# First-layer preparation regrouped over the engines, and the first expert block of four layers gathered on the chip

### What is the reference?

```python
h = _rms(x, g_mamba)
x_s, z = jnp.split(h @ w_in, 2, axis=-1)              # 384 + 384
xc = silu(conv_b + sum(xpad[:, k:k+T, :] * conv_w[:, k] for k in range(4)))
params = xc @ w_xproj                                  # 16 + 16 + 1
dt = softplus(log_dt @ w_dt + b_dt)
A_bar = jnp.exp(dt[..., None] * A)
Bu = dt[..., None] * B_coef[:, :, None, :] * xc[..., None]
# scan over time:  hst = Ab * hst + bu ;  y = einsum(hst, c)
y = (y + xc * D_skip) * silu(z)
x = residual + y @ w_out
...
topk_vals, topk_idx = jax.lax.top_k(h_flat @ w_router, TOP_K)
weights = softmax(topk_vals)
ffn = einsum('nef,efd->ned', silu(he @ w1) * (he @ w3), w2)   # per expert
out = sum over the picked experts of weight * (x_flat + ffn)
```

### What was edited?

In the first layer's preparation ScalarE takes the three chunk copies from VectorE; the parameter projection accumulates chunk by chunk in other PSUM banks and waits for the convolved chunks only; the relu of the step size goes from ScalarE to VectorE (add and max); and the log1p correction is subtracted without the division by u, so that the last of three ScalarE passes and its table load go, and with them three VectorE passes per chunk become one that does not depend on the logarithm. Step sizes are finished chunk by chunk. Constants, gate scaling and gate sums move from the first expert stage into the preparation.

In expert stages 0 to 3 block 0 is no longer gathered through DRAM: VectorE builds one-hot slots from the ranks, TensorE multiplies the normed tokens with them (`direct_pe`), and ScalarE moves the result to the block's input. Block 0 runs up and down to its end ahead of the turning of blocks 1 and 2. The turned tokens are copied out between the two passes of the statistics, and the lengths and the places of the dummy products change.

```diff
-WARM_TURN = [16, 16, 16, 16, 16, 16, 16, 16, 16, 16]
-WARM_GATE = [8, 8, 8, 8, 8]
-WARM_FILL = [10, 10, 10, 10, 10]
+WARM_TURN = [16, 5, 28, 28, 5, 28, 16, 5, 28, 5]
+RETURNED = {2: (0, 8), 3: (1, 18), 5: (2, 18), 8: (3, 18)}
+WARM_GATE = [4, 4, 4, 4, 4]
+WARM_FILL = [0, 0, 0, 0, 10]
+DIRECT = 1
+FETCHED = [DIRECT, DIRECT, DIRECT, DIRECT, NT]
...
         def turn_tiles_pe(pe, m, src, ready):
             keep_warm(pe, PH[:, 3, :], WARM_TURN[m])
+            if m in RETURNED:
+                j, n = RETURNED[m]
+                pe.wait_ge(sem("y_back0"), 16 * (j + 1))
+                keep_warm(pe, PH[:, 3, :], n)
...
 # mamba_pe
-            pe.wait_ge(sem("z_moved"), 2)
-            pe.wait_ge(sem("z_moved"), 3)
-            pe.wait_ge(sem("xc_ready"), NC_I)
-            for h in range(2):
-                for c in range(NC_I):
-                    last = pe.matmul(PH[0:33, h, 0:HF], w_xproj[:, c, :], XC[:, c, h * HF:(h + 1) * HF],
+            for c in range(NC_I):
+                pe.wait_ge(sem("xc_ready"), c + 1)
+                for h in range(2):
+                    last = pe.matmul(PY[0:33, h, 0:HF], w_xproj[:, c, :], XC[:, c, h * HF:(h + 1) * HF],
                                      start=(c == 0), stop=(c == NC_I - 1))
...
 # mamba_v
-                v.tensor_copy(XS[:, c, :, 3:]..., halves(c % 2)...).then_inc(sem("xs_moved"), 1)
...
+            constants_v(v)
+            gate_sums_v(v)
...
+            for c in range(NC_I):
+                v.wait_ge(sem("dt_abs"), c + 1)
+                last = v.tensor_scalar(two(DT[:, c, :]), DTP[c], b_dt[:, c:c + 1], 0.0, ALU.add, ALU.max)
...
             for c in range(NC_I):
-                v.wait_ge(sem("sp_inverse"), c + 1)
-                link(v, v.tensor_tensor(two(SP_D[:, c, :]), two(SP_D[:, c, :]), DTP[c], ALU.mult))
-                link(v, v.tensor_tensor(SP_L[:, c, :], SP_L[:, c, :], SP_D[:, c, :], ALU.subtract))
+                last = v.tensor_tensor(DT[:, c, :], DT[:, c, :], SP_D[:, c, :], ALU.subtract)
+            link(v, last)
+
+            def step_size(c):
+                v.wait_ge(sem("sp_ln"), c + 1)
                 v.tensor_tensor(DT[:, c, :], SP_L[:, c, :], DT[:, c, :], ALU.add).then_inc(sem("dt_final"), 1)
+                v.wait_ge(sem("dt_final"), c + 1)
                 v.tensor_tensor(DTX[:, c, :], DT[:, c, :], XC[:, c, :], ALU.mult).then_inc(sem("dtx"), 1)
+
+            step_size(0)
+            step_size(1)
...
 # mamba_act
-                act.activation(two(DT[:, c, :]), DTP[c], ACT.Relu, bias=b_dt[:, c:c + 1])
-            for c in range(NC_I):
-                act.wait_ge(sem("sp_ln"), c + 1)
-                act.activation(DTP[c], two(SP_L[:, c, :]), ACT.Exp, scale=-1.0).then_inc(sem("sp_inverse"), 1)
...
+            if j < 4:
+                link(v, v.scalar_tensor_tensor(rank1[:], pg[:, 0:NT, 0:DIRECT], 1.0, MB[:, :, 0:DIRECT], ALU.add, ALU.mult))
+                for b in range(DIRECT):
+                    for t in range(NT):
+                        v.tensor_scalar(ROW_SLOT[:, b, t, :], iota[:], 1.0, rank1[:, t, b:b + 1], ALU.add, ALU.is_equal)\
+                            .then_inc(sem("row_slots"), 1)
...
+        def direct_pe(pe, j, n, src, b):
+            pe.wait_ge(sem("normed"), NT * (n + 1))
+            for t in range(NT):
+                pe.wait_ge(sem("row_slots"), (j * DIRECT + b) * NT + t + 1)
+                rows = slice(0, ROWS[t])
+                pe.matmul(PY[:, b, 0:P], src[rows, t, 0:P], ROW_SLOT[rows, b, t, :], start=(t == 0), stop=(t == NT - 1),
+                          skip_group_check=True)
+                last = pe.matmul(PY[:, b, P:2 * P], src[rows, t, D2:D], ROW_SLOT[rows, b, t, :], start=False,
+                                 stop=(t == NT - 1), skip_group_check=True)
+            last.then_inc(sem("rows_turned"), 1)
...
 # experts_pe (moe0_pe alike)
-            turn_block_pe(pe, j, 0, 0)
+            for b in range(DIRECT):
+                direct_pe(pe, j, n, src, b)
+            fill_pe(pe, j)
             up_block(pe, j, 0, 0)
+            down_block(pe, j, 0, 0, 2)
             turn_block_pe(pe, j, 1, 1)
-            for b in range(2):
-                step(b, b)
+            turn_block_pe(pe, j, 2, 2)
+            up_block(pe, j, 1, 1)
+            step(1, 1)
...
 # moe0_pe
-            gate_sums_pe(pe)
-            pe.wait_ge(sem("gate_sums_moved"), 1)
...
 # moe0_v, routing_v
-            stats_v(v, src)
+            stats_v(v, src, lambda: turn_v(v, TURN[j]))
             scale_v(v, n, kind, eps, eps2)
-            turn_v(v, TURN[j])
```

More of the change, by code:

```diff
@@ L146, in build @@
         low_part = sb("low_part", [P, NBLK[4]])
+        rank1 = sb("rank1", [P, NT, DIRECT])
         own_row = sb("own_row", [P, 1])
@@ L304, in build @@
         SP_U, a1 = view(a_, [NC_I, N])
-        SP_L, a1 = view(a1, [NC_I, N])
-        SP_E, SP_D = DTX, YT
+        SP_D, a1 = view(a1, [NC_I, N])
+        SP_E, SP_L = DTX, YT
         assert a1 <= ARENA
@@ L375, in build @@
         HID = hT.rearrange("p a n -> p (a n)")[:, 0:BUFS * NCH * P].rearrange("p (s m n) -> p s m n", s=BUFS, m=NCH)
+        ROW_SLOT = hT.rearrange("p a n -> p (a n)")[:, 2 * NCH * P:2 * NCH * P + DIRECT * NT * P]\
+            .rearrange("p (b t n) -> p b t n", b=DIRECT, t=NT)
         HG, d_ = view(d_, [BUFS, FH])
@@ L412, in keep_warm, with stats_v @@
                           skip_group_check=True)
-        def stats_v(v, src):
+        def stats_v(v, src, between=None):
             for t in range(NT):
                 last = v.bn_stats(stats[:, t, :], src[:, t, :])
-            link(v, last)
+            last.then_inc(sem("v_chain"), 1)
+            chain["v"] += 1
+            if between:
+                between()
+            v.wait_ge(sem("v_chain"), chain["v"])
             for t in range(NT):
@@ L593, in mamba_pe @@
             pe.wait_ge(sem("params_moved"), 1)
+            pe.wait_ge(sem("z_moved"), 3)
             for c in range(NC_I):
@@ L599, in mamba_pe @@
                 last.then_inc(sem("dt_ready"), 1)
+            gate_sums_pe(pe)
             def mamba_out(c, tiles):
@@ L609, in mamba_pe @@
             pe.wait_ge(sem("diag_ready"), 1)
+            pe.wait_ge(sem("gate_sums_moved"), 1)
             for c in range(NC_I):
@@ L639, in mamba_v @@
             for c in range(NC_I):
-                v.wait_ge(sem("xz_ready"), c + 1)
-                v.tensor_copy(XS[:, c, :, 3:].rearrange("p (h b) t -> p h b t", h=2),
-                              halves(c % 2).rearrange("p h (b t) -> p h b t", t=T)).then_inc(sem("xs_moved"), 1)
                 v.wait_ge(sem("xs_moved"), c + 1)
@@ L656, in mamba_v @@
             v.wait_ge(sem("params_ready"), 1)
-            v.tensor_copy(two(PAR), halves(0, 33)).then_inc(sem("params_moved"), 1)
+            v.tensor_copy(two(PAR), PY[0:33, 0:2, 0:HF]).then_inc(sem("params_moved"), 1)
+            constants_v(v)
+            gate_sums_v(v)
             v.wait_ge(sem("a_exp"), 1)
@@ L662, in mamba_v @@
             for c in range(NC_I):
-                v.wait_ge(sem("sp_exp"), c + 1)
-                v.tensor_scalar(SP_U[:, c, :], SP_E[:, c, :], 1.0, None, ALU.add).then_inc(sem("sp_u"), 1)
-            for c in range(NC_I):
-                v.wait_ge(sem("sp_u"), c + 1)
-                last = v.scalar_tensor_tensor(SP_D[:, c, :], SP_U[:, c, :], -1.0, SP_E[:, c, :], ALU.add, ALU.subtract)
-            link(v, last)
-            for c in range(NC_I):
-                v.wait_ge(sem("sp_inverse"), c + 1)
-                link(v, v.tensor_tensor(two(SP_D[:, c, :]), two(SP_D[:, c, :]), DTP[c], ALU.mult))
-                link(v, v.tensor_tensor(SP_L[:, c, :], SP_L[:, c, :], SP_D[:, c, :], ALU.subtract))
-                v.tensor_tensor(DT[:, c, :], SP_L[:, c, :], DT[:, c, :], ALU.add).then_inc(sem("dt_final"), 1)
-            v.wait_ge(sem("dt_final"), NC_I)
+                v.wait_ge(sem("dt_abs"), c + 1)
+                last = v.tensor_scalar(two(DT[:, c, :]), DTP[c], b_dt[:, c:c + 1], 0.0, ALU.add, ALU.max)
+            link(v, last)
             for k in range(2):
@@ L679, in mamba_v @@
             for c in range(NC_I):
+                v.wait_ge(sem("sp_exp"), c + 1)
+                v.tensor_scalar(SP_U[:, c, :], SP_E[:, c, :], 1.0, None, ALU.add).then_inc(sem("sp_u"), 1)
+            v.wait_ge(sem("sp_u"), NC_I)
+            for c in range(NC_I):
+                last = v.scalar_tensor_tensor(SP_D[:, c, :], SP_U[:, c, :], -1.0, SP_E[:, c, :], ALU.add, ALU.subtract)
+            link(v, last)
+            for c in range(NC_I):
+                last = v.tensor_tensor(DT[:, c, :], DT[:, c, :], SP_D[:, c, :], ALU.subtract)
+            link(v, last)
+            def step_size(c):
+                v.wait_ge(sem("sp_ln"), c + 1)
+                v.tensor_tensor(DT[:, c, :], SP_L[:, c, :], DT[:, c, :], ALU.add).then_inc(sem("dt_final"), 1)
+                v.wait_ge(sem("dt_final"), c + 1)
                 v.tensor_tensor(DTX[:, c, :], DT[:, c, :], XC[:, c, :], ALU.mult).then_inc(sem("dtx"), 1)
```

(106 more changed lines are left out.)

### What does the profiler show before the change?

The page is one execution under the profiler, slowest core; times in us unless marked ns, Lnnn a source line. Parts: engine busy times, 40 slices in busy tenths (PEclk is TensorE's granted clock), DMA queues, the critical chain, the costliest instruction groups (busy, mean ns, idle before and its releaser), DMA issues.

```text
span 1078.5 us, 15765 instructions
## 1 busy us (share of the span) xinstructions
PE 892.9 (83%) x5536; PEld 698.2 (65%) x5562; DVE 525.9 (49%) x1588; ACT 255.9 (24%) x561; POOL 342.7 (32%) x319
## 2 busy tenths in 40 slices
PE   6736768799997799689699969889799579789992
PEld 5523445589996599547489956766599457546662
DVE  2649997533333422253622227663322348477774
ACT  0253331111111233132011102122111033234441
POOL 0009884212311243140144422000343100037872
PEclk9766898699998799865699998898899869889997
DMA  7371002547754488200547710530487100707852
GB/s 221 67 295 68 1 1 88 228 152 278 273 205 169 155 294 300 92 1 1 195 152 273 268 60 1 119 132 24 136 289 271 37 1 1 290 13 251 288 168 72
DMA packets 39683, 159.90 MB, mean 148 GB/s; under 512 B 13743, under 2 KB 18478, under 8 KB 29512
## 3 DMA queue, kind: packets, MB, share of 16 engines
q1 hardware_dynamic: 29672, 148.04, 39.4%
q0 software_dynamic: 9952, 11.13, 3.3%
HBM read 150.82 MB, written 18.64 MB: 157 GB/s over the span
## 4 chain that ended last, share of the span: by engine, by line
PE 66%; DVE 13%; DMA 6%; POOL 6%; ACT 5%; issue 3%; SPq 1%; DVEq 0%; POOLq 0%; ACTq 0%
PE PY L1147 14%; PE PH L1130 11%; PE PH L1135 7%; PE PH L411 4%; PE PH L1416 4%; POOL arena L762 3%; PE PY L1594 2%; PE PH L1836 2%; DMA arena<-moe_outputs 2%; PE PY L1616 2%; POOL arena L768 2%; DVE X L1086 2%; PE PH L1425 2%; ACT arena L1500 1%; DVE arena L690 1%
## 5 line engine op out<-in xcount | busy, mean ns | idle before, releaser
L1147 PE MATMUL PY<-arena,hT 128*128 128x192 f32 x1050 | 195.5, 334 | 2.8 <-DVE hT L1446 2.6
L1147 PEld LDWEIGHTS PY<-arena,hT 128*128 128x128 f32 x1050 | 168.1, 189 | 24.3 <-issue 16.1
L1056 POOL DMA_INDIRECT moe_outputs<-out_rows,rows_of_blk x99 | 100.9, 1019 | 233.5 <-DVE out_rows L1164 176.6
L1130 PE MATMUL PH<-XGT,arena 128*128 128x128 f32 x1056 | 136.6, 280 | 9.5 <-DVE XGT L1122 4.0
L1130 PEld LDWEIGHTS PH<-XGT,arena 128*128 128x128 f32 x1056 | 126.7, 194 | 14.0 <-issue 12.1
L1048 POOL DMA_INDIRECT XIN<-moe_inputs,rows_of_blk x99 | 101.5, 1025 | 94.9 <-DVE rows_of_blk L983 49.8
L461 POOL TENSOR_TENSOR rstd<-var_eps,minus_half 128x5 f32<-128x5 f32 x13 | 15.4, 1188 | 283.9 <-DVE var_eps L427 158.5
L1164 DVE COPY out_rows<-PY 128x192 f32<-128x192 f32 x54 | 19.3, 358 | 142.8 <-PE PY L1147 142.8
L411 PE MATMUL PH<-ones_b 128*128 128x512 bf16 x268 | 84.1, 464 | 2.4 <-issue 1.4
L762 POOL TENSOR_TENSOR arena<-arena 128x592 f32<-128x592 f32 x48 | 68.9, 1468 | 51.6 <-DVE arena L680 51.0
L1135 PE MATMUL PH<-XGT,arena 64*128 64x128 f32 x1056 | 83.3, 291 | 0.0
(11 more groups left out here) (299 smaller groups left out, 1382.7 us busy)
## 6 DMA issues: line engine op xcount, KB each, us to landing
arena<-in_m_w SPq DMA_DIRECT2D x37, 1152.0 KB, 5.2
arena<-in_m_w SPq DMA_DIRECT2D x17, 1729.0 KB, 7.5
arena<-in_m_w SPq DMA_DIRECT2D x29, 771.0 KB, 5.1
arena<-in_m_w SPq DMA_DIRECT2D x17, 1251.0 KB, 8.0
arena<-bc_rows SPq DMA_DIRECT2D x8, 1184.0 KB, 14.9
arena<-moe_outputs SPq DMA_DIRECT2D x10, 480.0 KB, 4.2
arena<-in_patches SPq DMA_DIRECT2D x3, 640.0 KB, 6.6
moe_outputs<-zeros POOLq DMA_DIRECT2D x1, 1920.0 KB, 15.0
```

Source lines behind the costliest of these rows:

```text
L1056: p.indirect_dma_start(out=YD, out_offset=bass.IndirectOffsetOnAxis(rows_of_blk[:, b:b + 1], 0), in_=out_rows[:, s, :], in_offset=None, bo ...
L1130: pe.matmul(PH[:, banks[i], q * P:(q + 1) * P], up_weight(j, s, pair, i, q), XGT[:, s, 0, :], start=(q == 0), stop=False, skip_group_check ...
L1147: last = pe.matmul(PY[:, s % 2, 0:D], HID[:, s, m, :], down_weight(j, w, m), start=(m == 0), stop=(m == CHUNKS[j] - 1))
```

### How fast was the old version?

| | |
|---|---|
| median of 3 runs | 1069.92 us (1068.48 to 1081.53) |
| profiled execution, its time / span | 1080.3 us / 1078.5 us |
| TensorE / weight loads busy | 83% / 65% of the span |
| VectorE / ScalarE / GpSimd busy | 49% / 24% / 32% |
| chain that ended last, by engine | PE 66%, DVE 13%, DMA 6%, POOL 6%, ACT 5%, issue 3% |
| granted TensorE clock, preparation (22 to 81 us) | 0.70 |
| granted clock, entry of expert stage 1 (345 to 366 us) / its blocks (366 to 457 us) | 0.57 / 0.97 |

### Faster or slower?

The edit saved 2.8% of the run time.

The changed kernel takes 1042.47 us (median of 4 runs, 1040.34 to 1044.12) against 1069.99 us, a ratio of 0.9719 with a 95% interval of [0.9649, 0.9789]: 27.5 us by the medians. (The means of all runs have this ratio; the two medians alone would give 0.974.) Of all runs of this document one was slow, 1070.81 us of the kernel with the new preparation alone; that kernel's ratio leaves it out, its median does not.

What follows compares the result with a forecast made beforehand. TensorE limits the expert loops, left alone; the change acts on serial waits in the Mamba preparation and expert stage entries. 6 + 8 + 15 + 1 = 30 us, from 1069.9 to 1040 us, between 1028 and 1053.

Steps and rivals of the forecast that it cites:

- Preparation, forecast 6 us: Mamba preparation: fewer serial passes, a table load and the relus gone, less added VectorE work, take 6 us off the path.
- the nine VectorE passes of the log1p correction: Preparation, ahead of GpSimd's first product: nine passes of 0.78 us and one product span 7.9 us; two passes (1.6 us) stay.
- Stage 0, forecast 8 us: Entry of expert stage 0: block 0 starts right behind the table, where 8.9 us lay before the first up product; 8 us.
- 1.80 us of gate-sum products: Expert stage 0, between table and first up product: gate sums counted at 1.80 us of the 8.9 us there.
- The forecast's 1 us for the one-hot slots: Expert stage 0: the one-hot slots cost about 1 us back, estimated as five short VectorE passes.
- Stages 1 to 3, forecast 5 us each: Expert stages 1 to 3: block 0 during the gather, earlier turn copies and shorter dummies, less slots; 15 us in all.
- block 0 fills the wait for the gather: Stages 1 to 3: block 0's up and down (down 2.15 us) run while the gather, 2.39 us behind its issue, is under way.
- the earlier turn copies: Expert stages 1 to 3: copying turned tokens earlier counts towards the 5 us each, with no size of its own.
- the shorter dummies: Expert stages: shorter dummies stop delaying stage 0's count (1.35 us), count towards stages 1 to 3, and give stage 4 1 us.
- Stage 4, forecast 1 us: Expert stage 4: it has shorter dummies only, taken as 1 us.
- The feared loss: Stage entries: fewer dummies lower the clock; two blocks at half clock in four stages lose 36 us, ending at 1076 us.

### Why the time was forecast nearly right, and which steps were wrong

1042.47 us were measured where 1040 was forecast. That the total held was in part luck: by the traces the forecast set 16.5 us too little for the preparation, stage 0 and two attentions and 11.0 us too much for stages 1 to 4.

**The main cause.** The work of the engines stayed the same (TensorE was busy for 892.9 us before and 890.4 after); two groups of serial waits went. The new preparation alone, put into the old kernel, lowered its time by 1.9% (ratio 0.9806, about 21 us), and the new stages alone, with the old preparation, by 1.8% (0.9821, about 19 us). In the stages the gain comes from two edits that need each other: the first expert block is taken on the chip, and the dummy products have new numbers and places, none of them between table and first block. With the first block gathered through DRAM again the changed kernel lost 1.3% (14 us), with all dummies put back 1.6% (17 us).

**Preparation, forecast 6 us.** It went from 48.2 and 42.7 us (two traces with the old one) to 34.0 us (mean of four: 34.8, 32.8, 33.2, 35.2), 11.5 us. The term that was priced, the nine VectorE passes of the log1p correction and what stands ahead of them, was right in size: from the end of the input products to GpSimd's first product 27.1 us became 21.4. With only the division back it took 24.0, so about half of this hangs on the division; the rest is put down to the new order of the other passes, which no run changed alone. What failed is the step that left the input products out: they went from 20.5 and 16.2 us to 12.2 (13.9 in one trace). TensorE had waited 1.60 us for VectorE to copy the last chunk out of its bank, and ran partly at half clock; with the copies alone put back on VectorE the products took 16.8 us, with the same 1.60 us wait. The time of that kernel (ratio 0.9731) can't be told from the changed kernel's 0.9719, so this price is one of traces only.

**Stage 0, forecast 8 us.** It came to 10.8: 148.3 us became 137.5 (mean of 138.5, 136.9 and 137.0). 5.6 of them are the gate sums and constants that moved into the preparation (the old stages behind the new preparation took 142.7 us), where the forecast had counted 1.80 us of gate-sum products. 2.9 us of this lay between table and first up product; most of the rest is that the first up products then ran at full clock, 1.58 us in place of 2.90. The forecast's 1 us for the one-hot slots was right in size: 1.2 to 1.4 us more from the count to the table (3.7 us became 4.9 to 5.1 by the timeline).

**Stages 1 to 3, forecast 5 us each.** This step was wrong. They gave 0.8, 2.2 and 2.9 us (111.2 to 110.4, 117.4 to 115.2, and 211.6 to 208.6 with the attention ahead of stage 3, means of the four traces with the new stages). In the last of these stretches the attention up to its output projection became 1.7 us longer (88.1 to 89.8), and what lies behind it, stage 3 included, 4.6 us shorter (123.5 to 118.9). The reasoning saw that block 0 fills the wait for the gather, but not that its up product, activation and down product form a chain with nothing beside it. From the end of the table to the point at which block 0 was through and block 1 was up, stage 1 took 13.6 us before and 12.9 to 15.4 after, no clear gain: a ScalarE table load of 1.28 us stood on the chain, and the down product took 3.7 to 4.2 us in place of 2.2 behind 3.17 us in which TensorE stood still. Stage 2 went from 14.4 to between 11.8 and 11.9 us, its first up products at half clock (2.90 us); stage 3, with neither, from 14.0 to between 9.3 and 9.4, as forecast. The slots were not what cost too much: here too they lengthened the way from count to table by 1.2 to 1.4 us only. Nor did the earlier turn copies give much: from the end of stage 0 to the end of stage 1's count 21.2 us became 19.1, but 20.6 with all dummies put back.

The forecast also took the shorter dummies for a gain by themselves. (Their number hardly changed, 250 before and 256 after by the lists in the diff: there are fewer ahead of the counts and none behind the table in stages 0 to 3, and more ahead of the turn of stage 1 and of three attentions.) The sum of stages 0 to 3 (with the third attention) in us, all with the new preparation, says otherwise:

```
                      old dummies   new dummies
block 0 gathered         581.4         586.0
block 0 on the chip      582.2         572.0
```

(The lower right is the mean of three traces, the others are one trace each; the upper left also has the turned tokens copied after the statistics. The whole times agree that either edit without the other lies above the upper left, and only both together below it: 0.9806 of the kernel before in the upper left, 0.9853 in the upper right, 0.9877 in the lower left, and 0.9719, 0.9731 and 0.9729 for the three kernels of the lower right.) With a gathered block the dummies lie under the wait for the gather, and fewer of them only lower the clock (the first up products of stage 1 then took 2.90 us, 1.58 in the kernel before); with block 0 on the chip they stand on the path, 3.9 us in stage 0, and eat what block 0 gives. Only both together gain, 9.4 us. The credit that the forecast gave to each by itself was too simple.

**Stage 4, forecast 1 us.** None: 137.9 us became 138.8.

**Not in the sum at all.** The fourth layer's attention became 5.6 us shorter (78.1 to 72.5). The only edit in it is the dummies ahead of its turn, 46 in place of 16. Its pairs of sequences took 39.2 us at a granted clock of 0.95 to 0.96 in all five traces with the 46, also where the first blocks were gathered, and 45.4, 45.4 and 41.9 us at 0.81, 0.81 and 0.88 in the three with the 16. So the clock goes with the dummies, but the 41.9 us belong to a kernel with the new stages and the old dummies, and no run changed these dummies alone: how much is theirs is open. And in the second layer's attention one line, which the forecast did not price, makes 16 transposes (16 records, 4.6 us busy) of 16 multiplications by the identity (32 records, 7.4 us); with the rest of that stage, 72.0 us became 69.4, and 69.4 also with all dummies put back.

**The feared loss.** The forecast's way to the other side, blocks at half clock in every stage for want of dummies, showed in the changed kernel's trace in the first up products of stages 0 and 2 (2.90 us against 1.58) and in stage 1's first down product (3.69 us against 2.15); in stages 1 and 3 the first up products took 1.48 us, as the clock had already risen, and in two other traces those of stage 0 took 1.58 us too.

By the traces the terms add up to 11.5 + 10.8 + 5.9 + 8.2 - 0.9 = 35.5 us, above the 27.5 us of the medians; the profiled run of the kernel before was some 10 us above its median, at a granted clock of 0.869 over the whole run, and how much of these terms a typical run has is open.

### What carries over to other kernels?

Work that fills a wait pays only if what used to fill that wait leaves with it: price the filler (dummies, table loads, serial chains) on the new path, not the old one. Before pricing the passes that an edit removes, look for the producer that waits for the same engine: here the copies held TensorE's banks, 4.6 us of input products in the traces, though the whole time does not show it. One trace is one draw of TensorE's clock: the same input products took 20.5 and 16.2 us in two traces of the same code, so the price of a stage should be read from several. Dummies belong to the stage that runs behind them, too: the largest gain outside the forecast's sum, 5.6 us, came behind dummies that were added, though no run shows how much of it is theirs.

### What did the runs show of the hardware?

The same input products (48 records) took 12.2 us at a granted clock of 1.00 (that is 2.4 GHz), 13.9 at 0.88 and, with waits, 20.5 at 0.70. Ahead of them TensorE had been idle for 0.65 us in the first (with dummies up to the turn), for 2.05 and 0.65 us in the second, and for 2.05 and 1.88 us in the third. The Trainium skill (TensorE: Matmul & The Clock Gate, "HAM oscillation — how this bites in real kernels") describes a kernel in which every wait for a DMA between two bursts of products, each longer than any wait here, puts the clock back to half. These traces don't settle it for the shorter waits: behind the same wait of 1.60 us the last sixteen records took 7.62, 5.94 and 4.25 us in three traces, and none of the runs varied the wait alone.

In the changed kernel's trace a change of function on ScalarE cost its table load and 0.03 us more. ScalarE in the preparation after the change:

```profile
53.27 0.75 ACT L764 ACTIVATE arena<-PY,b_dt_s 128x592 f32<-128x592 f32 x1 [1.22 <-PE PY L610]
54.04 1.28 ACT L767 ACT_TABLE_LOAD   x1
55.33 1.87 ACT L767 ACTIVATE arena<-arena 128x592 f32<-128x592 f32 x3
```

From the end of one function (54.02 us) to the start of the next are 1.31 us. The Trainium skill (ScalarE: Activation LUTs, "What ACT_TABLE_LOAD costs") states 1.28 us for the load, which the trace has, and 2.66 us with a drain, which it has not; the measurement decides: with the division put back, the table load in front of its exponential stood on the chain with 1.28 us.
